# A decoder layer's last steps: the first half's output formed earlier, and three waits of the tensor engine moved

## The chip, the cores and the metric

The kernel runs on all 8 cores of one Trainium2 chip. Each core computes one sequence of 512 tokens by itself; nothing is exchanged between cores. The metric is the device time in microseconds of the slowest core.

The engines of a core are called PE (TensorE, matrix products and transposes), ACT (ScalarE), DVE (VectorE), POOL (GpSimd) and SP (SyncE, which issues DMA transfers). Each works off its own list of instructions in order, and they wait for each other on semaphores. Products land in eight PSUM banks of 128 x 512 float32.

## What is computed

Three blocks, each with a residual and a layer norm (x is 8 x 512 x 256):

```python
x = _layernorm(x + _L0_attn_ref(x, ...))             # gated causal linear attention, 16 heads
x = _layernorm(x + _L0_xattn_ref(x, ctx, ctx, ...))  # cross attention, 16 heads of 16
x = _layernorm(x + _L0_ffn_ref(x, ...))              # ffn: real(ifft(fft(x) @ w)) + bias

# cross attention
score = einsum('bhqd,bhkd->bhqk', qh, kh) / sqrt(hd)
attn = softmax(score)
out = einsum('bhqk,bhkd->bhqd', attn, vh)            # then reshaped, @ W_o + b_o
```

The ffn is linear in x, so the kernel folds both transforms and the weights into one 256 x 256 matrix ("mix") and applies that.

## The kernel before

The 512 tokens are two halves of 256, u = 0 and u = 1, each two tiles of 128. Products that need more precision are made of three matmuls (line 408): each operand is split into a high part, which ACT copies (line 885 for one turned tile), and a low part, which DVE subtracts (line 1097).

**Cross attention** runs in 32 steps n = 4 * grp + kt. A group grp = 0 to 7 is four heads of one half of the queries (0 to 3 are the first half, 4 to 7 the second), kt is a block of 128 keys. In step n PE computes the scores (`scores_by_key`, line 732) into two of the banks PJ0, PJ1, T0, ACT takes the exponential (line 1037), and PE weighs the values of the step before (`weigh(n - 1)`, line 746) into bank OA. After a group's last weighing ACT keeps the sums (`keep_sums`, line 1016), PE turns them back into bank OB (`turn_back`, line 756), and DVE divides by the denominators into `att_out` (`normalise`, lines 1265 and 1267). `turn_back(grp)` stands in step 4 * grp + 6. Bank OB is also used for rows of maxima (line 611), which DVE empties at line 1256.

**Behind the attention of a half** come, for that half:
- `turn_tile(att_out, u, c)`: a 128-column part c of the attention is transposed into S1 or T1 (line 779) and split by ACT and DVE;
- `begin_attention(u)` and `project_turned(u, c)`: the residual (line 766) and the product with W_o go into the sums `X2_SUMS[u]`;
- `norm_statistics`, `scales` and `norm` on DVE (lines 1192 to 1214), with a part of the norm on ACT (line 1028), give x2;
- `turn_tile(acc, u, c)`, the bias (line 761) and the residual of x2, and `mix(u)` into `OUT_SUMS[u]`;
- statistics and norm again, then a store by SP (line 356).

With ACT's part in a scale there are two forms: with a square root on ACT (`root`, line 1022), which needs another table than the exponentials, or by three rounds of iteration on DVE alone.

The order is written out by hand: constants such as `TURN_ATT` name the step at whose end a piece stands, and the loop over `STEPS` on PE, ACT and DVE looks each of them up. The pieces of the first half stand in steps 24 to 30, its mix behind the loop. PE's `claim(bank)` waits until the bank's last user has been emptied; `evacuated_last(OB)` waits for the last claim of OB, whoever made it.

Of the kernel before, what the change touches and what calls it, by code (L numbers as in the profile page):

```python
# [19 lines left out]
def decoder_kernel(nc, x, x_turned, ctx_turned, w_kv, w_vg, w_qk, w_out, w_qo, qk_bias, b_v, b_o, w_fold, f_bias,  # L20
                   consts, wave_table, out):
    T, C = x.shape[1] * P, x.shape[2]
# [9 lines left out]
    NG = 8  # L32
# [4 lines left out]
    with ExitStack() as stack:  # L37
# [208 lines left out]
        TURN_STEPS = {4 * grp + 6: grp for grp in range(NG - 1)}  # L246
        TURN_GATED, PROJECT_GATED, TURN_X1, PROJECT_QUERIES = 0, 2, 4, 5
        SPECTRUM_AT, MIX_AT = 7, 11
        TURN_ATT, PROJECT_ATT, TURN_X2, TURN_FIRST = 24, 26, 30, 29
        KEY_RING = [PJ0, PJ1, T0]  # L250
        QUERY_RING = [S0, S1, T1]
        TURN_BANKS = [S1, T1]
        X2_SUMS = [[(S0, 0), (S0, C)], [(S0, 0), (PJ1, 0)]]
        OUT_SUMS = [[(T0, 0), (T0, C)], [(PJ0, 0), (OA, 0)]]

        def row_unit(k):
            u, rest = divmod(k, 2 * PER_SIDE)
# [42 lines left out]
        def _(sp):  # L300
# [49 lines left out]
            for grp in range(3, NG):  # L350
                stack_maxima(sp, grp, 0)
            for u in range(2):
                sp.wait_ge(normed_by_act, 4 + u)
                if u == 1:
                    sp.wait_ge(out_ready, 1)
                sp.dma_start(out[:, 2 * u:2 * u + 2, :], acc[:, 2 * u:2 * u + 2, :]
                             ).then_inc(stored, 16)
# [36 lines left out]
        def _(pe):  # L394
            uses = dict.fromkeys(BANKS, 0)

            def claim(bank):
                if uses[bank]:
                    pe.wait_ge(evacuated[bank], uses[bank])
                uses[bank] += 1  # L400

            def evacuated_last(*banks):
                for bank in banks:
                    pe.wait_ge(evacuated[bank], uses[bank])

            def three(out, lhs, rhs, start, stop):
                for n, (i, j) in enumerate(((0, 0), (0, 1), (1, 0))):
# [329 lines left out]
            def weigh(n):  # L737
# [11 lines left out]
                if kt == NT - 1:  # L749
                    last.then_inc(full_act[OA], 1)  # L750

            def turn_back(grp):
                pe.wait_ge(evacuated[OA], sums_use[grp])
                claim(OB)
                for i in range(2):
                    last = pe.transpose(ps[OB][:, i * P:(i + 1) * P], oT[:, grp % 2, i * P:(i + 1) * P], ident)  # L756
                last.then_inc(full_dve[OB], 1)

            def add_bias(sums, bias):
                for bank, col in sums:  # L760
                    pe.matmul(ps[bank][:, col:col + C], ones_row[:], bias, start=col == 0, stop=False,
                              skip_group_check=True)

            def add_residual(sums, u, start):
                for i, (bank, col) in enumerate(sums):
                    pe.matmul(ps[bank][:, col:col + C], ident, acc[:, 2 * u + i, :], start=start and col == 0, stop=False,
                              skip_group_check=True)

            def claim_sums(sums):
                for bank in dict(sums):  # L770
                    claim(bank)
# [3 lines left out]
            def turn_tile(src, u, c):  # L775
                bank = TURN_BANKS[c]
                claim(bank)
                for i in range(2):
                    last = pe.transpose(ps[bank][:, i * P:(i + 1) * P], src[:, 2 * u + i, c * P:(c + 1) * P], ident)
                last.then_inc(full_act[bank], 1)  # L780
                turned[c] = bank, uses[bank]
# [11 lines left out]
                for i in range(2):  # L793
                    add_turned(X2_SUMS[u], i, weight(WO), u, c)

            def begin_attention(u):
                pe.wait_ge(biased, u + 1)
                claim_sums(X2_SUMS[u])
                add_residual(X2_SUMS[u], u, True)

            def mix(u):
                for i in range(2):
# [7 lines left out]
            for n, (grp, kt) in enumerate(STEPS):  # L810
                if kt == 0:
                    for m in range(SIDES):
                        pe.wait_ge(mrow_landed[m][grp % 2], 32 * (grp // 2 + 1))
                scores_by_key(n)
                if n in ROWS_AT:
                    scores_by_query(ROWS_AT[n])
                if n > 0:
                    weigh(n - 1)
                if n == SPECTRUM_AT:
                    spectrum()  # L820
                if n in TURN_STEPS:
                    turn_back(TURN_STEPS[n])
                if n in MAXIMA_AT:
                    max_rows(MAXIMA_AT[n], OB)
                if n == MIX_AT:
                    mix_matrix()
                if n == TURN_GATED:
                    turn_gated(LAST, OB)
                if n == PROJECT_GATED:
                    out_project(LAST)  # L830
                if n == TURN_X1:
                    turn_x1(1, T1)
                if n == PROJECT_QUERIES:
                    project_queries(1, T1)
                if n == TURN_ATT:
                    evacuated_last(OB)
                    for c in range(NC):
                        turn_tile(att_out, 0, c)
                if n == PROJECT_ATT:
                    begin_attention(0)  # L840
                    for c in range(NC):
                        project_turned(0, c)
                if n == TURN_X2:
                    pe.wait_ge(x2_ready, 1)
                    for c in range(NC):
                        turn_tile(acc, 0, c)
                if n == TURN_FIRST:
                    evacuated_last(OB)
                    turn_tile(att_out, 1, 0)
            begin_attention(1)  # L850
            project_turned(1, 0)
            weigh(len(STEPS) - 1)
            claim_sums(OUT_SUMS[0])
            add_bias(OUT_SUMS[0], fb_row[:])
            turn_back(NG - 1)
            add_residual(OUT_SUMS[0], 0, False)
            evacuated_last(OB)
            turn_tile(att_out, 1, 1)
            claim_sums(OUT_SUMS[1])
            add_bias(OUT_SUMS[1], fb_row[:])  # L860
            project_turned(1, 1)
            pe.wait_ge(mix_lo_done, 1)
            mix(0)
            pe.wait_ge(x2_ready, 2)
            pe.wait_ge(normed_by_act, 3)
            for c in range(NC):
                turn_tile(acc, 1, c)
            add_residual(OUT_SUMS[1], 1, False)
            mix(1)

        @block.scalar
        def _(act):
# [160 lines left out]
            for n, (grp, kt) in enumerate(STEPS):  # L1033
# [23 lines left out]
                        high_tile(TURN_BANKS[c], 0, c)  # L1057
                if n == TURN_FIRST:
                    high_tile(TURN_BANKS[0], 1, 0)
            act.wait_ge(filled, 5)  # L1060
            act.activation(rs_e[:], eps_col[:], ACT.Sqrt)
            keep_sums(NG - 1)
            high_tile(TURN_BANKS[1], 1, 1)
            root((1,))
            norm((3,), X2_SUMS[1][1:])
            for c in range(NC):
                high_tile(TURN_BANKS[c], 1, c)
            root((0,))
            norm((0, 1), OUT_SUMS[0])
            root((1,))  # L1070
            norm((3,), OUT_SUMS[1][1:])

# [1 line left out]
        def _(dve):  # L1074
# [269 lines left out]
            for n, (grp, kt) in enumerate(STEPS):  # L1344
# [21 lines left out]
                    norm((0, 1), X2_SUMS[0], x2_ready)  # L1366
                if n == TURN_FIRST:
                    low_tile(TURN_BANKS[0], 1, 0)
            normalise(NG - 1)
            low_tile(TURN_BANKS[1], 1, 1)  # L1370
            norm_statistics((1,), X2_SUMS, True)
            scales((1,), True, True)
            norm((2,), X2_SUMS[1], x2_ready)
            norm_statistics((0,), OUT_SUMS, True)
            for c in range(NC):
                low_tile(TURN_BANKS[c], 1, c)
            scales((0,), True, True)
            norm_statistics((1,), OUT_SUMS, True)
            scales((1,), True, True)
            norm((2,), OUT_SUMS[1], out_ready)  # L1380
# [75 lines left out]
```

## Time and profile before

| | us |
|---|---|
| median of 3 runs | 217.32 (215.93 to 221.24) |
| the profiled execution's own time | 216.65 |
| its span on the slowest core (core 6) | 214.9 |
| spans of the eight cores | 211.2 to 214.9 |
| busy in the span: PE | 189.4 (88%) |
| DVE | 141.9 (66%) |
| ACT | 104.4 (49%) |
| POOL | 22.0 (10%) |

The span goes from the first to the last instruction of a core; 1.75 us of the profiled execution's time lie around it. All times below are microseconds from the span's start. Step 24 ends at about 182.8, the last weighing at 198.7, and the last instruction of PE at 209.6. The clock of PE has two levels, shown as 1.00 (2.4 GHz) and 0.50 (1.2 GHz); a mean over a stretch lies between.

### The profile page before, as it was taken

How to read it: one execution, taken by the hardware profiler on the slowest of the kernel's cores; microseconds unless marked ns; L12 is line 12 of the kernel's file. 1: busy time of each engine (PE TensorE's matmuls, PEld its weight loads, DVE VectorE, ACT ScalarE, POOL GpSimd, SP SyncE). 2: the span in 40 equal slices, each digit the busy share in tenths (PEclk: the TensorE clock that was granted, in tenths of full speed). 3: DMA queues.
4: the chain of work that ended last, by engine and by line, in shares of the span. 5: the costliest groups of instructions: out<-in, count | busy, mean ns of one | idle time of the engine just before them, and what ended most of it. 6: DMA issues, size and time to landing. Idle time of an engine off the chain costs nothing.

```text
span 214.9 us, 3909 instructions; the slowest of 8 cores (211.2 to 214.9 us)
## 1 busy us (share of the span) xinstructions
PE 189.4 (88%) x1488; PEld 141.3 (66%) x1488; DVE 141.9 (66%) x340; ACT 104.4 (49%) x211; POOL 22.0 (10%) x40
## 2 busy tenths in 40 slices
PE   0499999999999999999998988698898997989960
PEld 0497998998878989888767945355453443556750
DVE  1258698968398588644956888657377996263383
ACT  3287556636345432542322063535647876568132
POOL 8400000000000000050000101015104111000000
PEclk9999999999999999999999999669999999699999
DMA  5999976369600000072000000006300000000002
GB/s 80 305 174 207 296 232 127 90 84 267 236 0 3 0 0 3 0 119 32 0 0 3 2 0 5 0 2 106 45 0 2 6 2 1 6 0 3 0 0 98
DMA packets 7102, 13.63 MB, mean 63 GB/s; under 512 B 1644, under 2 KB 2732, under 8 KB 7084
## 3 DMA queue, kind: packets, MB, share of 16 engines
q1 hardware_dynamic: 6012, 12.29, 22.2%
q0 software_dynamic: 928, 1.08, 4.4%
q8 instruction: 12, 0.20, 0.5%
q14 instruction: 6, 0.05, 0.1%
q10 hardware_dynamic: 144, 0.00, 0.0%
HBM read 9.57 MB, written 0.52 MB: 47 GB/s over the span
## 4 chain that ended last, share of the span: by engine, by line
PE 69%; DVE 12%; ACT 7%; DMA 6%; issue 3%; SPq 1%; ACTq 0%; DVEq 0%
PE ps_PJ L408 18%; PE ps_T L408 8%; PE ps_OA L746 6%; PE ps_S L603 4%; PE ps_OA L508 3%; DMA wqk_lo<-raw 3%; PE ps_S L461 3%; PE ps_PJ L732 3%; PE ps_OB L508 3%; DMA raw<-in_w_qk 3%; DVE rowmax L1250 3%; PE ps_OB L505 2%; ACT arena L1037 2%; PE ps_T L732 1%; PE ps_OB L756 1%
## 5 line engine op out<-in xcount | busy, mean ns | idle before, releaser
L1250 DVE TENSOR_REDUCE rowmax<-ps_S 128x1 f32<-128x512 f32 x53 | 34.5, 685 | 6.1 <-PE ps_S L603 5.3
L1037 ACT ACTIVATE arena<-ps_PJ 128x512 f32<-128x512 f32 x43 | 24.4, 593 | 17.2 <-PE ps_PJ L732 16.9
L408 PE MATMUL ps_PJ<-ta_hi,wqk_hi 128*128 128x256 f32 x64 | 20.4, 319 | 8.9 <-DVE wqk_lo L1102 8.5
L746 PE MATMUL ps_OA<-arena,v 128*32 128x256 f32 x256 | 21.8, 414 | 0.3 <-ACT arena L1016 0.3
L408 PEld LDWEIGHTS ps_PJ<-ta_hi,wqk_hi 128*128 128x128 f32 x64 | 13.1, 205 | 9.9 <-DVE wqk_lo L1102 8.7
L408 PE MATMUL ps_PJ<-ta_lo,wqk_hi 128*128 128x256 f32 x64 | 18.8, 294 | 0.0
L408 PE MATMUL ps_PJ<-ta_hi,wqk_lo 128*128 128x256 f32 x64 | 18.8, 294 | 0.0
L896 ACT ACTIVATE arena<-ps_PJ 128x512 f32<-128x512 f32 x16 | 9.6, 597 | 15.1 <-PE ps_PJ L408 15.0
L901 ACT ACTIVATE v<-ps_PJ 128x256 f32<-128x256 f32 x14 | 5.4, 385 | 20.7 <-PE ps_PJ L408 20.7
L1108 DVE SCALAR_TENSOR_TENSOR arena<-arena 128x512 f32<-128x512 f32 x16 | 11.1, 691 | 6.2 <-ACT arena L897 6.1
L1037 ACT ACTIVATE arena<-ps_T 128x512 f32<-128x512 f32 x21 | 12.5, 594 | 2.9 <-PE ps_T L732 2.8
L408 PEld LDWEIGHTS ps_PJ<-ta_lo,wqk_hi 128*128 128x128 f32 x64 | 13.2, 206 | 0.0
L408 PEld LDWEIGHTS ps_PJ<-ta_hi,wqk_lo 128*128 128x128 f32 x64 | 13.1, 204 | 0.0
L908 ACT ACTIVATE arena<-ps_T 128x512 f32<-128x512 f32 (+1 forms) x8 | 3.9, 492 | 16.6 <-PE ps_T L473 16.6
L408 PE MATMUL ps_PJ<-wvg_hi,ta_hi 128*128 128x512 f32 x28 | 11.7, 418 | 0.0
L408 PE MATMUL ps_PJ<-wvg_lo,ta_hi 128*128 128x512 f32 x28 | 11.1, 396 | 0.0
L408 PE MATMUL ps_PJ<-wvg_hi,ta_lo 128*128 128x512 f32 x28 | 11.0, 394 | 0.0
L1136 DVE TENSOR_TENSOR arena<-ps_S,ident_mask 128x512 f32<-128x512 f32 x16 | 10.3, 683 | 0.0
L285 POOL DMA_DIRECT2D wqk_hi<-raw x3 | 1.6, 545 | 84.4 <-ACT raw L923 84.4
L746 PEld LDWEIGHTS ps_OA<-arena,v 128*32 128x32 f32 x256 | 5.2, 110 | 7.6 <-issue 5.8
L897 ACT ACTIVATE arena<-ps_PJ 128x512 f32<-128x512 f32 x16 | 9.5, 593 | 0.0
L461 PE MATMUL ps_S<-arena 64*128 64x128 f32 x128 | 9.3, 285 | 0.0
(266 smaller groups left out, 479.8 us busy)
## 6 DMA issues: line engine op xcount, KB each, us to landing
raw<-in_w_vg SPq DMA_DIRECT2D x4, 512.0 KB, 14.4
raw<-in_w_qk SPq DMA_DIRECT2D x3, 512.0 KB, 15.9
raw<-in_w_out SPq DMA_DIRECT2D x4, 256.0 KB, 12.0
raw<-in_w_fold SPq DMA_DIRECT2D x2, 512.0 KB, 10.1
raw<-in_x_turned SPq DMA_DIRECT2D x2, 256.0 KB, 4.8
raw<-in_w_qk SPq DMA_DIRECT2D x2, 256.0 KB, 6.0
raw<-in_ctx_turned SPq DMA_DIRECT2D x1, 512.0 KB, 9.6
raw<-in_w_kv SPq DMA_DIRECT2D x2, 256.0 KB, 12.9
```

The source lines that it names most:

```text
L408: last = pe.matmul(out, lhs[i], rhs[j], start=start and n == 0, stop=stop and n == 2, skip_group_check=True)
L461: last = pe.matmul(ps[SB[h]][:, ch], k1[hd, i % 2, ch], q1[hd, i % 2, ch], start=True, stop=True)
L508: last = pe.matmul(o[:, h * V1:(h + 1) * V1], sT[:, h, ch], v1[:, i % 2, e, 2 * j + h, :], start=False, stop=True, skip_group_check=True)
L603: pe.matmul(ps[bank][:], qs[u][r, j, (t % 2) * P:(t % 2 + 1) * P], ks_of(j, r, slice(0, T)), start=True, stop=True).then_inc(full_dve[bank ...
L732: last = pe.matmul(ps[bank][:, jj * HALF:(jj + 1) * HALF], ks_of(2 * g + jj, r, slice(kt * P, (kt + 1) * P)), qs[u][r, 2 * g + jj, :], sta ...
L746: last = pe.matmul(ps[OA][32 * j:32 * j + 32, 0:HALF], v2[:, kt, 4 * (grp % 4) + j, :], probs[:, n % 2, 2 * m + jj, :], start=(kt == 0), s ...
L896: act.activation(e_part[:, side, :], ps[PJ[side]][:], ACT.Exp)
L897: act.activation(r_part[:, side, :], ps[PJ[side]][:], ACT.Relu).then_inc(elu_halves, 1)
L1037: act.activation(probs[:, n % 2, 2 * m:2 * m + 2, :], ps[bank][:].rearrange("p (h t) -> p h t", h=2), ACT.Exp, scale=QUERY_SCALE).then_inc ...
L1108: dve.scalar_tensor_tensor((q1, k1)[side][:, i % 2, :], e_part[:, side, :], 1.0, r_part[:, side, :], ALU.min, ALU.add).then_inc(evacuated[ ...
L1136: dve.tensor_tensor(sT[:, h, :].rearrange("p (c t) -> p c t", c=4), ps[SB[h]][:].rearrange("p (c t) -> p c t", c=4), causal.unsqueeze(1).t ...
L1250: dve.tensor_reduce(rowmax[:, 4 * u + j // 2, t % 2, at_col:at_col + 1], ps[bank][:], X, ALU.max).then_inc(evacuated[bank], 1)
```

## The change

Five things, all at the end of the kernel. PE's waits on OB ask for the group's own sums (`attention_turned(grp)`) instead of the last claim of OB. The first half's projection moves from step 26 to 25, the turn of its x2 from step 30 to 29 together with bias and residual of its output, and its mix into step 30; DVE forms its scale there by iteration instead of with ACT's root, and ACT applies it right behind the last high tile of the attention. The second half's first turned tile moves from step 29 to 28. Its residual is split into the parts before and after the last weighing, and its first projection stands behind the last `turn_back`. The sums of the second half's x2 lie in PJ1 and T0 instead of S0 and PJ1, those of the first half's output in S0 instead of T0. ACT's table load for the root stands behind `keep_sums(7)`.

```diff
-        TURN_ATT, PROJECT_ATT, TURN_X2, TURN_FIRST = 24, 26, 30, 29
+        TURN_ATT, PROJECT_ATT, TURN_FIRST, TURN_X2, MIX_X2 = 24, 25, 28, 29, 30
-        X2_SUMS = [[(S0, 0), (S0, C)], [(S0, 0), (PJ1, 0)]]
-        OUT_SUMS = [[(T0, 0), (T0, C)], [(PJ0, 0), (OA, 0)]]
+        X2_SUMS = [[(S0, 0), (S0, C)], [(PJ1, 0), (T0, 0)]]
+        OUT_SUMS = [[(S0, 0), (S0, C)], [(PJ0, 0), (OA, 0)]]
...
@@ sync
-                sp.wait_ge(normed_by_act, 4 + u)
+                sp.wait_ge(normed_by_act, 3 + 2 * u)
...
@@ tensor
-            def evacuated_last(*banks):
-                for bank in banks:
-                    pe.wait_ge(evacuated[bank], uses[bank])
+            turned_back = {}
+
+            def attention_turned(grp):
+                pe.wait_ge(evacuated[OB], turned_back[grp])
+
             def turn_back(grp):
                 pe.wait_ge(evacuated[OA], sums_use[grp])
                 claim(OB)
+                turned_back[grp] = uses[OB]
...
-            def begin_attention(u):
+            def begin_attention(u, i):
                 pe.wait_ge(biased, u + 1)
-                claim_sums(X2_SUMS[u])
-                add_residual(X2_SUMS[u], u, True)
+                bank, col = X2_SUMS[u][i]
+                if col == 0:
+                    claim(bank)
+                pe.matmul(ps[bank][:, col:col + C], ident, acc[:, 2 * u + i, :], start=col == 0, stop=False,
+                          skip_group_check=True)
...
                 if n == TURN_ATT:
-                    evacuated_last(OB)
+                    attention_turned(3)
                     for c in range(NC):
                         turn_tile(att_out, 0, c)
                 if n == PROJECT_ATT:
-                    begin_attention(0)
+                    for i in range(2):
+                        begin_attention(0, i)
                     for c in range(NC):
                         project_turned(0, c)
                 if n == TURN_X2:
                     pe.wait_ge(x2_ready, 1)
                     for c in range(NC):
                         turn_tile(acc, 0, c)
+                    claim_sums(OUT_SUMS[0])
+                    add_bias(OUT_SUMS[0], fb_row[:])
+                    add_residual(OUT_SUMS[0], 0)
                 if n == TURN_FIRST:
-                    evacuated_last(OB)
+                    attention_turned(5)
                     turn_tile(att_out, 1, 0)
-            begin_attention(1)
+                if n == MIX_X2:
+                    pe.wait_ge(mix_lo_done, 1)
+                    mix(0)
+            begin_attention(1, 0)
+            weigh(len(STEPS) - 1)
+            begin_attention(1, 1)
+            turn_back(NG - 1)
             project_turned(1, 0)
-            weigh(len(STEPS) - 1)
-            claim_sums(OUT_SUMS[0])
-            add_bias(OUT_SUMS[0], fb_row[:])
-            turn_back(NG - 1)
-            add_residual(OUT_SUMS[0], 0, False)
-            evacuated_last(OB)
+            attention_turned(NG - 1)
             turn_tile(att_out, 1, 1)
             claim_sums(OUT_SUMS[1])
             add_bias(OUT_SUMS[1], fb_row[:])
             project_turned(1, 1)
-            pe.wait_ge(mix_lo_done, 1)
-            mix(0)
             pe.wait_ge(x2_ready, 2)
-            pe.wait_ge(normed_by_act, 3)
+            pe.wait_ge(normed_by_act, 4)
             for c in range(NC):
                 turn_tile(acc, 1, c)
-            add_residual(OUT_SUMS[1], 1, False)
+            add_residual(OUT_SUMS[1], 1)
             mix(1)
...
@@ scalar
+            keep_sums(NG - 1)
             act.wait_ge(filled, 5)
             act.activation(rs_e[:], eps_col[:], ACT.Sqrt)
-            keep_sums(NG - 1)
             high_tile(TURN_BANKS[1], 1, 1)
+            norm((0, 1), OUT_SUMS[0])
             root((1,))
             norm((3,), X2_SUMS[1][1:])
             for c in range(NC):
                 high_tile(TURN_BANKS[c], 1, c)
-            root((0,))
-            norm((0, 1), OUT_SUMS[0])
             root((1,))
             norm((3,), OUT_SUMS[1][1:])
...
@@ vector
                 if n == TURN_FIRST:
                     low_tile(TURN_BANKS[0], 1, 0)
+                if n == MIX_X2:
+                    norm_statistics((0,), OUT_SUMS, False)
+                    scales((0,), False, True)
             normalise(NG - 1)
             low_tile(TURN_BANKS[1], 1, 1)
             norm_statistics((1,), X2_SUMS, True)
             scales((1,), True, True)
             norm((2,), X2_SUMS[1], x2_ready)
-            norm_statistics((0,), OUT_SUMS, True)
             for c in range(NC):
                 low_tile(TURN_BANKS[c], 1, c)
-            scales((0,), True, True)
             norm_statistics((1,), OUT_SUMS, True)
             scales((1,), True, True)
             norm((2,), OUT_SUMS[1], out_ready)
```

## Rows read from the trace of the kernel before

**Rows 1.** The chain of waits of the page, share of the span by engine

```profile
PE 69%; DVE 12%; ACT 7%; DMA 6%; issue 3%; SPq 1%; ACTq 0%; DVEq 0%
```

**Rows 2.** Stretch of two cores: length, PE busy, granted clock, DMA share, GB/s

```profile
core 4: us, PE busy (x), PEclk, DMA share, GB/s
181.00:189.00 8.00, 7.15 (x74) 1.00 0.02 4
...
core 6: us, PE busy (x), PEclk, DMA share, GB/s
181.00:189.00 8.00, 6.57 (x45) 0.79 0.02 4
```

**Rows 3.** Timeline of PE, core 6: start, us, instruction, idle before and releaser

```profile
182.22 0.44 PE L779 MATMUL ps_S<-ident_mask,spare 128*128 128x128 f32 x2 [1.27 <-DVEq L1258]
...
186.30 1.65 PE L766 MATMUL ps_S<-acc,ident_mask 128*128 128x256 f32 x4
...
190.56 0.35 PE L732 MATMUL ps_T<-wqk_lo,ks_rest 50*128 50x256 f32 x1 [0.20 <-ACT arena L1037]
```

**Rows 4.** Timeline of PE, core 4, the same steps

```profile
180.12 0.44 PE L779 MATMUL ps_S<-ident_mask,spare 128*128 128x128 f32 x2 [1.27 <-DVEq L1258]
...
185.63 0.50 PE L732 MATMUL ps_PJ<-wqk_lo,ks_rest 50*128 50x256 f32 x4
...
186.90 0.35 PE L732 MATMUL ps_T<-wqk_lo,ks_rest 50*128 50x256 f32 x1 [0.21 <-ACT arena L1037]
```

**Rows 5.** The chain in order of time, core 6: start, us on the chain, what

```profile
187.95 1.41 PE ps_S L408 x12
...
193.58 0.43 PE ps_PJ L732 x4
194.01 0.57 PE ps_OA L746 x8
194.58 0.37 PE ps_OB L756 x2
...
198.73 1.06 PE ps_T L761 x4
...
200.15 0.86 PE ps_T L766 x4
```

**Rows 6.** Timeline of DVE, core 6: statistics, norms of x2, normalising of a group

```profile
189.40 0.76 DVE L1192 BATCH_NORM_STATS2 bn<-ps_S 128x6 f32<-128x256 f32 x2 [2.32 <-PE ps_S L408]
...
192.64 0.99 DVE L1214 TENSOR_SCALAR acc<-ps_S,mv,rs_y 128x256 f32<-128x256 f32 x2
...
195.00 0.21 DVE L1265 RECIPROCAL rsum<-ps_OB 128x8 f32<-128x8 f32 x1 [0.53 <-PE ps_OB L756]
195.24 0.29 DVE L1267 TENSOR_TENSOR spare<-ps_OB,rsum 128x128 f32<-128x128 f32 x1
```

**Rows 7.** Timeline of ACT, core 6: table load, last sums, a high tile

```profile
196.96 1.28 ACT L1061 ACT_TABLE_LOAD   x1
...
198.79 0.39 ACT L1016 ACTIVATE arena<-ps_OA 128x256 f32<-128x256 f32 x1 [0.34 <-PE ps_OA L746]
...
206.53 0.38 ACT L885 ACTIVATE tb_hi<-ps_S 128x256 fp32r<-128x256 f32 x1 [0.55 <-PE ps_S L779]
```

**Rows 8.** Timeline of PE, core 6, behind the last weighing

```profile
200.85 0.38 PE L779 MATMUL ps_T<-ident_mask,spare 128*128 128x128 f32 x2
...
204.27 0.28 PE L408 MATMUL ps_T<-mix_hi,tb_lo 128*128 128x256 f32 x1
206.08 0.41 PE L779 MATMUL ps_S<-ident_mask,acc 128*128 128x128 f32 x2 [1.54 <-DVEq L1217]
...
207.95 0.39 PE L408 MATMUL ps_PJ<-mix_hi,tb_hi 128*128 128x256 f32 x1 [0.38 <-DVE tb_lo L1097]
```

**Rows 9.** Timeline of DVE, core 6: the low tile ahead of the last mix

```profile
207.48 0.42 DVE L1097 TENSOR_TENSOR tb_lo<-ps_S,tb_hi 128x256 fp32r<-128x256 f32 x1
```

**Rows 10.** Core 6 earlier: PE's longest wait near a clock fall, and a stretch

```profile
135.95 1.39 PE L603 MATMUL ps_S<-ks_rest,wqk_hi 48*128 48x512 f32 x2 [1.97 <-DVE rowmax L1250]
...
142.00:143.00 1.00, 1.00 (x4) 0.50 0.00 0
```

More of the change, by code:

```diff
@@ L762, in add_bias, with add_residual @@
                               skip_group_check=True)
-            def add_residual(sums, u, start):
+            def add_residual(sums, u):
                 for i, (bank, col) in enumerate(sums):
-                    pe.matmul(ps[bank][:, col:col + C], ident, acc[:, 2 * u + i, :], start=start and col == 0, stop=False,
+                    pe.matmul(ps[bank][:, col:col + C], ident, acc[:, 2 * u + i, :], start=False, stop=False,
                               skip_group_check=True)
```

## The prediction, made before the changed kernel had run

> **What bounds the kernel now.** I read the page first, then the timeline of each engine from 180 us on, then the chain of waits, then clock and cores. The chain of what ended last is 69% TensorE (PE), 12% VectorE (DVE) and 7% ScalarE (ACT) [rows 1], but the three do not take turns evenly. Up to the last weighing, PE is the busy one. From there to the end the chain changes hands: attention sums, statistics, scale, norm, turn, mix, statistics, norm, store. Three things matter here.
>
> First, PE waits 1.27 us before the turn of the first half's attention in step 24, released by DVE's row of maxima [rows 3]. Core 4 has the same wait [rows 4].
>
> Second, behind that wait the granted clock falls to its lower level (1.2 GHz) on some cores: over 181 to 189 us the mean is 0.79 on core 6 and 1.00 on core 4 [rows 2]; cores 1, 2, 3, 6 and 7 show 0.79, the others 1.00. From the turn of step 24 to the scores of step 28, core 6 takes 190.56 - 182.22 = 8.34 us [rows 3] and core 4 takes 186.90 - 180.12 = 6.78 [rows 4]. They do the same work, so this one fall costs 1.56 us. The slowest core, which sets the time, has paid it.
>
> Third, the first half's mix is free today. It ends with the matmul at 204.27, after which PE is still idle for 1.54 us until the second half's x2 is normalised, at 206.08 [rows 8].
>
> **The change, part by part.**
>
> *The wait in step 24 goes.* Step 24 now asks only for the normalising behind turn_back(3), which is long past, not for the row of maxima that was just put into OB. PE's wait began at 182.22 - 1.27 = 180.95 [rows 3]. The two turned tiles take about 0.5 (one is 0.38 long, and they overlap [rows 8]), so step 25's scores start at 181.5. ACT is not in the way: its two copies for these tiles no longer wait either. Scores take 0.43 and weighing 0.57 [rows 5], so weigh(24) ends at 182.5.
>
> *The first half's residual and projection move from step 26 to 25.* Residual 0.86, twelve matmuls 1.41 [rows 5]: they end at about 184.75, against 189.36 before (187.95 + 1.41). Before, 1.27 of that was the wait and 1.56 the clock.
>
> *What this does on DVE's queue.* DVE works in the order of the steps. The statistics and norms of x2 now stand in step 25, ahead of normalise(5) in step 26; before, normalise(5) went first. The chain starts 0.04 behind the projection (189.40 against 189.36), so at 184.9 with the hand-over's spread. It takes 192.64 - 189.40 = 3.24 up to the norms, 0.99 for the norms [rows 6], and I allow 0.25 for the hand-over behind them. So normalise(5) starts at 189.4 and, at 195.24 + 0.29 - 195.00 = 0.53 [rows 6], ends at 189.95. Its result is wanted by turn_tile(att_out, 1, 0), which the change moves from step 29 to 28. PE on its side: step 26 starts at 184.8, turn_back(5) adds 0.37 [rows 5] beside the 1.0 of scores and weighing, step 27 starts at 186.15. Steps with nothing added are 1.27 apart, the last 0.21 of it a wait for ACT's exponentials (185.63 to 186.90 [rows 4]). Step 28 starts at 187.4 and its weighing ends at 188.45. PE then stands until 190.05: **a new wait of 1.6 us**, in place of the 1.27 that was removed. Behind it on PE's queue is all the rest of the kernel; ACT runs dry after step 28's exponentials. I reckon the bounds of this wait at 1.2 (hand-overs all short) and 1.9.
>
> *First half's output in steps 29 and 30.* Step 29: scores and weigh(28) end at 191.35, and the two turns of x2 start at about 191.5, since S1 has to pass through ACT and DVE first. Turns 0.5, bias 1.06, residual 0.86 [rows 5]: 193.95. Step 30: scores, weighing, turn_back(6) 1.3, then the mix, 1.4: 196.65. Of this the bias was on PE before too; residual and mix are 2.3 us in a stretch where PE is the bound. Step 31's scores and weigh(30) 1.0, half a residual 0.43: 198.1. The last weighing waits for ACT's exponentials until 198.4 and ends at 199.0, against 198.09 + 0.57 = 198.66 before (ACT's keeping of the sums came at 198.79 [rows 7]; it now comes at 199.1).
>
> *Around the last weighing.* The other half residual hides the keeping of the sums, and the six matmuls of project_turned(1, 0), 0.7, now hide normalise(7). That hiding is worth 0.7 on PE, but DVE sets the time: the first output's statistics start when the mix is done, at 196.85, take 3.24 and a further small operation of 0.2, so normalise(7) can't start before 200.3. It ends at 200.85 and the turn of tile (1, 1) starts at 200.95, against 200.85 [rows 8]. **Sum up to this turn: +0.1.** ACT's table load of 1.28 [rows 7] moves behind the keeping of the sums: it ends at about 200.8 and the small root at 201.05, before the tile is there for ACT at 201.3. I cost it at nothing; with that cover gone it would cost up to 1.5. The first half's output norms on ACT (about 1.0, as DVE's 0.99 for two tiles) fit between that tile's copy and the second half's variance; nothing waits for them.
>
> *The tail.* DVE no longer has the first output's statistics between the second half's norm and its low tiles. The low tile that started at 207.48 [rows 9] waited for them; ACT's part was there at 206.53 + 0.38 = 206.91 [rows 7]. PE has its residual until 207.4, so mix(1) starts at about 207.45, not 207.95 [rows 8]: **-0.5**. All behind it moves along. The first half is stored 7 us earlier; its transfer was over before the last one began, so I give this nothing (bounds 0 and -0.2).
>
> At the full clock the sum is 216.65 - 0.5 + 0.1 = 216.25, against the profiled execution's own 216.65 (span 214.9 and 1.75 around it). The median of the runs is 217.32, 0.67 above it.
>
> *The clock.* That sum has used up the 1.56 that core 6 lost; whether the clock stays up is the question. In the middle the new wait is 1.6, after waits for ACT of 0.2 in step 27. The trace has this wait of 1.27 in step 24, after which five of eight cores fell, and one of 1.97 at 135.95 [rows 10], after which core 6 fell too. 1.6 lies between. So I expect the slowest core to fall again: +1.56. In the tail the filler is gone: the old mix ended at 206.08 - 1.54 = 204.54 and took 1.41, so PE now ends project_turned(1, 1) at about 203.1 and has nothing until 206.2, **3.1 us idle** where it was 1.54. That is longer than any wait followed by a fall above, while 1.54 and 0.38 [rows 8] were not followed by one. After it come two turns, the residual and the mix, about 2.7 us of PE work, now on the path. Bounds for a fall there: 0.9 (clock back early) and 2.2 (residual 0.86 and mix 1.36 doubled). I take 1.5, near the 1.56 of the fall that has a price.
>
> The Trainium skill ("TensorE: Matmul & The Clock Gate", section "HAM oscillation — how this bites in real kernels") has a rule of thumb for how long an idle gap must be before the clock is throttled, and all gaps here are shorter than it. By that rule no fall would come and the time would be 216.25. The trace does not agree, since 1.27 was enough on five cores; I keep that outcome as a rival.
>
> **Sum: 216.25 + 1.56 + 1.5 = 219.3 us**, 0.9% over the median.
>
> **Rivals.**
> A, one fall only: middle or tail, 217.8. For it: three cores did not fall after 1.27. Against: the slowest of eight cores counts, and eight cores meet each wait at different moments.
> B, no fall: 216.25, so not slower than before. It needs all the cores that matter to stay up through 1.6 and 3.1 us of idle.
> C, the low clock lasts twice as long in the middle. After the wait at 135.95 core 6 is still at 0.50 at 142 [rows 10]. That adds another 1.6: 220.9, and with the 0.67 between profiled run and median 221.5. From 221.7 on the result is slower by over 2%, so one hidden price more (the table load's cover gone) decides it.
> D, the new wait in step 28 isn't there: the order on DVE would have to cost less than I think. Then 1.5 less and no fall in the middle: 216.25 - 1.5 + 1.5 = 216.25 with a fall in the tail, 214.75 without.
>
> **Chances.** Forecast 0.47, A 0.25, B 0.11, C 0.12, D 0.05. The range goes from 216.2 (B) to 221.5 (C with the median's distance), which leaves out part of C and of D and the spread of the runs. What a measurement of this kernel can tell from no change is about 2%, that is 213.0 to 221.7: faster 0.03 (D with a gain more), same 0.84, slower 0.13 (C with a price more).
>
> **What would show it.** In the timeline: step 24's turn without a wait; a wait of PE of about 1.6 before the turn of tile (1, 0), released by DVE's normalise; the mix into S0 inside step 30; normalise(7) starting directly behind the first output's scale; an idle stretch of PE of about 3 us before the last two turns; mix(1) directly behind its residual. In the clock: 0.5 to 0.6 in stretches around 190 to 194 and 206 to 209 on the slowest core. Wrong would be: no wait in step 28 (DVE's order), the clock at 1.00 in the tail, or a turn of tile (1, 1) more than 1 us before 200.85.

## The result, and the profile after

| | before | after |
|---|---|---|
| median of the runs beside each other, us | 218.45 | 223.74 |
| ratio, 95% interval | | 1.032 (1.022 to 1.041) |
| span of the slowest core, profiled execution | 214.9 (core 6) | 221.6 (core 3) |
| spans of the eight cores | 211.2 to 214.9 | 217.3 to 221.6 |

The changed kernel is slower by 3.2%. The chip has a slower state in some executions whatever the kernel, and the ratio leaves them out (it sets 223.1 to 224.07 against 215.93 and 217.32), while the medians hold one such execution after and two before. The prediction was 219.3, range 216.2 to 221.5, with 0.13 on slower by over 2%. So it was wrong in size and in class.

The timeline of PE after the change, on core 3: start, length, instruction, and in brackets the idle time before it with its releaser. First the middle:

```profile
181.91 0.38 PE L781 MATMUL ps_S<-ident_mask,spare 128*128 128x128 f32 x2
...
188.53 0.35 PE L728 MATMUL ps_T<-wqk_lo,ks_rest 50*128 50x256 f32 x1 [0.21 <-ACT arena L1045]
...
191.06 0.44 PE L781 MATMUL ps_S<-ident_mask,spare 128*128 128x128 f32 x2 [1.46 <-DVE spare L1274]
...
191.86 0.90 PE L742 MATMUL ps_OA<-arena,v 128*32 128x256 f32 x8
...
193.74 2.07 PE L763 MATMUL ps_S<-fb_row,ones_row 1*128 1x256 f32 x4
195.74 2.08 PE L768 MATMUL ps_S<-acc,ident_mask 128*128 128x256 f32 x4
197.75 0.79 PE L728 MATMUL ps_PJ<-wqk_lo,ks_rest 50*128 50x256 f32 x4
198.47 1.08 PE L742 MATMUL ps_OA<-arena,v 128*32 128x256 f32 x8
199.48 0.69 PE L758 MATMUL ps_OB<-ident_mask,arena 128*128 128x128 f32 x2
```

Step 24's turn at 181.91 has no wait any more [rows 3]. In its place stands a wait of 1.46 us in step 28, ahead of the turn of tile (1, 0), released by DVE's normalise. Behind it, with the clock down, products take 1.7 to 1.9 times as long. From start to start the bias takes 2.00 (193.74 to 195.74) where it took 1.06, scores and weighing 0.72 and 1.01 where they took 0.43 and 0.57 on the chain [rows 5].

Then the tail of the same core:

```profile
206.56 0.44 PE L781 MATMUL ps_T<-ident_mask,spare 128*128 128x128 f32 x2
206.93 0.69 PE L763 MATMUL ps_PJ<-fb_row,ones_row 1*128 1x256 f32 x2
207.47 0.59 PE L763 MATMUL ps_OA<-fb_row,ones_row 1*128 1x256 f32 x2
...
211.84 0.41 PE L781 MATMUL ps_S<-ident_mask,acc 128*128 128x128 f32 x2 [2.89 <-DVEq L1224]
...
214.17 0.41 PE L404 MATMUL ps_PJ<-mix_hi,tb_lo 128*128 128x256 f32 x1
```

PE is idle for 2.89 us where it was 1.54 [rows 8], and the mix behind it runs at 0.41 a matmul where full speed shows 0.28.

DVE on core 3 around the new wait, and around the last group:

```profile
185.98 0.76 DVE L1199 BATCH_NORM_STATS2 bn<-ps_S 128x6 f32<-128x256 f32 x2 [1.75 <-PE ps_S L404]
...
189.23 0.99 DVE L1221 TENSOR_SCALAR acc<-ps_S,mv,rs_y 128x256 f32<-128x256 f32 x2
190.47 0.21 DVE L1272 RECIPROCAL rsum<-ps_OB 128x8 f32<-128x8 f32 x1 [0.24 <-DVE acc L1221]
190.71 0.29 DVE L1274 TENSOR_TENSOR spare<-ps_OB,rsum 128x128 f32<-128x128 f32 x1
...
205.91 0.16 DVE L1217 SCALAR_TENSOR_TENSOR rs_m<-mv,rs_y 128x2 f32<-128x2 f32 x1
205.98 0.20 DVE L1272 RECIPROCAL rsum<-ps_OB 128x8 f32<-128x8 f32 x1
```

Statistics and norms of x2 stand ahead of normalise(5), which starts at 190.47 though PE's sums had been in OB since 187.3. The same happens to normalise(7): it starts at 205.98, and the last operation of the first output's scale at 205.91.

The clock on core 3 in equal stretches: length, PE busy, granted clock, DMA share, GB/s:

```profile
188.00:192.00 4.00, 2.33 (x30) 1.00 0.00 0
192.00:196.00 4.00, 4.00 (x17) 0.51 0.00 0
196.00:200.00 4.00, 4.00 (x19) 0.50 0.00 0
200.00:204.00 4.00, 4.00 (x27) 0.71 0.01 4
204.00:208.00 4.00, 3.95 (x27) 1.00 0.00 0
208.00:212.00 4.00, 1.11 (x9) 1.00 0.17 66
212.00:216.00 4.00, 4.00 (x19) 0.57 0.00 0
```

There is one fall in each of the two places. The first one is long: PE had its lower level (1.2 GHz) there for 10.2 us on cores 0, 1, 3 and 4 and for 6.8 us on the other four. Before the change five cores had it for 3.4 us behind step 24's turn and three not at all.

**The 6.7 us between the two profiled spans, piece by piece**, core 6 before and core 3 after, by PE's timeline:

| stretch | before | after | difference |
|---|---|---|---|
| start to where step 24's turn could start | 180.95 | 181.91 | +0.96 |
| from there to the turn of tile (1, 1) | 19.90 | 24.65 | +4.75 |
| to the first turn of the second half's x2 | 5.23 | 5.28 | +0.05 |
| to the end of PE | 3.52 | 4.50 | +0.98 |
| to the end of the span | 5.30 | 5.26 | -0.04 |

The first line lies ahead of all that was changed. It differs from core to core and from execution to execution (that turn starts between 177.8 and 182.1 in this one), and says nothing of the change. The second line is the result.

### The profile page after: what moved, and what is told of

It is laid out like the page before. It is cut to its first block, busy times and chain, and to the rows that moved or that the text cites. A ratio compares the mean times of both kernels' runs of the same rounds, so it can differ in the third digit from the quotient of the medians.

```text
span 221.6 us, 3913 instructions; the slowest of 8 cores (217.3 to 221.6 us)
## 1 busy us (share of the span) xinstructions
PE 195.7 (88%) x1488; PEld 144.9 (65%) x1488; DVE 142.8 (64%) x346; ACT 104.1 (47%) x210; POOL 22.0 (10%) x40
## 3 DMA queue, kind: packets, MB, share of 16 engines
q1 hardware_dynamic: 6012, 12.29, 20.5%
## 4 chain that ended last, share of the span: by engine, by line
PE 62%; DVE 15%; DMA 11%; ACT 5%; issue 4%; SPq 2%; ACTq 0%; DVEq 0%
PE ps_PJ L404 14%; DMA raw<-in_w_qk 8%; PE ps_OA L742 6%; PE ps_T L404 6%; PE ps_S L599 4%; PE ps_OA L504 3%; PE ps_S L457 3%; DMA wqk_lo<-raw 3%; PE ps_OB L504 3%; PE ps_PJ L728 3%; DVE rowmax L1257 2%; PE ps_OB L501 2%; PE ps_S L404 2%; DVE bn L1199 2%; SPq L304 1%
## 5 line engine op out<-in xcount | busy, mean ns | idle before, releaser
L404 PE MATMUL ps_PJ<-ta_lo,wqk_hi 128*128 128x256 f32 x64 | 18.9, 296 | 0.0
L1143 DVE TENSOR_TENSOR arena<-ps_S,ident_mask 128x512 f32<-128x512 f32 x16 | 10.2, 681 | 0.0
## 6 DMA issues: line engine op xcount, KB each, us to landing
raw<-in_w_qk SPq DMA_DIRECT2D x3, 512.0 KB, 17.2
```

What stands on the lines that cost most here:

```text
L404: last = pe.matmul(out, lhs[i], rhs[j], start=start and n == 0, stop=stop and n == 2, skip_group_check=True)
L1143: dve.tensor_tensor(sT[:, h, :].rearrange("p (c t) -> p c t", c=4), ps[SB[h]][:].rearrange("p (c t) -> p c t", c=4), causal.unsqueeze(1).t ...
```

## The experiments

The theory after this reading: DVE's order makes a wait in step 28, the wait brings a fall of the clock, and the low clock, not the moved work, is most of the loss. The rival: residual, bias and mix in steps 29 and 30 are what costs, and the clock would fall by them alone. All runs were timed beside the kernel before, in three series: e1 to e4, e5 to e8 and e9 to e12, with medians of the kernel before of 217.40, 216.92 and 217.31. The changed kernel was in none of them; it has its own series of four executions, and its ratio is known to 1% either way. So a difference of medians to it is good to about 2 us, and the stretches of the traces say more. The table gives for each kernel the median, the ratio with its interval, and from its trace the stretch M, from step 24's turn to the turn of tile (1, 1), and the stretch E, from the first turn of the second half's x2 to PE's end, over the eight cores.

| kernel | us | ratio | M | E |
|---|---|---|---|---|
| before | | 1 | 17.1 or 18.6 (and 1.27 ahead) | 3.5 |
| after | 223.74 | 1.032 (1.022 to 1.041) | 23.1 to 24.7 | 4.5 to 5.4 |
| e1_own_sums | 214.49 | 0.989 (0.986 to 0.991) | 17.2 | 3.5 |
| e2_fill_middle | 219.44 | 1.010 (1.008 to 1.013) | 20.1 | 4.4 to 5.4 |
| e3_fill_tail | 221.41 | 1.019 (1.015 to 1.024) | 23.1 to 24.7 | 3.0 |
| e4_fill_both | 217.74 | 1.001 (0.999 to 1.004) | 20.1 | 3.0 |
| e5_first_29 | 218.17 | 1.004 (1.000 to 1.007) | 18.9 (one core 20.5) | 4.3 to 5.4 |
| e6_bias_rows | 219.29 | 1.012 (1.007 to 1.018) | 19.7 or 21.25 | 4.5 |
| e7_first_29_fill_tail | 216.60 | 0.999 (0.995 to 1.002) | 18.9 | 3.0 |
| e8_before_fill_24 | 215.54 | 0.994 (0.991 to 0.998) | 17.1 (and 1.27 ahead) | 3.5 |
| e9_fill_one_row | 223.48 | 1.031 (1.026 to 1.037) | 23.2 to 24.7 | 4.2 to 4.6 |
| e10_own_sums_rows | 215.65 | 0.993 (0.990 to 0.996) | 17.1 | 3.5 |
| e11_rows_first_29_fill_tail | 216.28 | 0.996 (0.993 to 1.000) | 18.5 | 3.0 |
| e12_normalise_first | 223.10 | 1.024 (1.018 to 1.030) | 20.4 to 23.6 | 4.4 to 5.3 |

### The wait and the fall, each taken away in the middle and in the tail

e2 keeps PE busy in the wait of step 28, with products that nobody reads; e3 does so in the tail; e4 does both.

```diff
+            def fill(bank, times):
+                for n in range(times):
+                    three(ps[bank][:, 0:C], [h[:, n % NC, 0:P] for h in tb], [h[:, n % NC, :] for h in weight(WO)],
+                          True, True)
...
                 if n == TURN_FIRST:
+                    pe.wait_ge(evacuated[T1], uses[T1])
+                    fill(T1, 4)
                     attention_turned(5)
...
             project_turned(1, 1)
+            fill(OB, 8)
             pe.wait_ge(x2_ready, 2)
```

> The changed kernel with 12 matmuls whose product nobody reads (1.4 us at the full clock) into T1, ahead of the turn of tile (1, 0) in step 28, where PE waits 1.46 us for DVE's normalise(5). Theory (the wait brings the fall, and the low clock costs the time): PE's clock is 1.00 from 185 to 205 us, the stretch from the turn of tile (1, 0) to the last turn of x2 shrinks from 19.3 to 20.8 us to about 16.2, and the time drops by 3.1 to 4.6 us, to 219 to 220.5. Rival (the work in the steps is what costs): the same or 0.1 us more, 223.7, clock low all the same.

> The changed kernel with 24 matmuls whose product nobody reads (2.8 us at the full clock) into OB, behind the second half's last projection, where PE is idle for 2.89 us until x2 is there. Theory: the clock stays at 1.00 through the last two turns, the residual and the mix; from the last turn of x2 to the end 8.3 us instead of 9.76, so 1.45 us less: about 222.3. Rival (the low clock in the tail is left over from the middle or comes anyway): no change, 223.7.

> Both fillers together. Theory: the gains add up, 4.6 to 6.1 us less than the changed kernel: 217.7 to 219, about the time before, and what is left against it is the moved work. Rival (one fall only moves to another wait): 220 or more.

e2 came to 219.44, 4.3 us under the changed kernel, e3 to 221.41, 2.3 under it, e4 to 217.74, 6.0 under it. e3's 2.3 is more than the 1.45 expected, and its trace shows the expected 1.5. PE did more work in all three and waited for the same events: in e2, too, the turn of tile (1, 0) starts 9.2 us behind step 24's turn. Core 5 of e2, in the stretch that was at half clock before:

```profile
188.00:192.00 4.00, 3.93 (x38) 1.00 0.00 0
192.00:196.00 4.00, 3.98 (x31) 1.00 0.01 4
```

No core of e2 or e4 shows a low clock between step 24's turn and the tail. The tail of e3 and e4 has no fall either, and stretch E is 3.0 us in e4 against 4.5 after and 3.5 before. PE on core 2 of e4, at the turns of step 24, of tile (1, 1) and of x2:

```profile
182.10 0.38 PE L781 MATMUL ps_S<-ident_mask,spare 128*128 128x128 f32 x2
...
202.17 0.44 PE L781 MATMUL ps_T<-ident_mask,spare 128*128 128x128 f32 x2
...
207.44 0.41 PE L781 MATMUL ps_S<-ident_mask,acc 128*128 128x128 f32 x2 [0.17 <-DVEq L1232]
```

M is 202.17 - 182.10 = 20.07 here. So the low clock is 4.6 us of M on the slowest core (24.65 - 20.07) and 1.5 us of E. The theory's numbers for the stretches hold, and the rival falls.

### The new wait by itself

e5 turns tile (1, 0) one step later, as late as before the change.

```diff
-        TURN_ATT, PROJECT_ATT, TURN_FIRST, TURN_X2, MIX_X2 = 24, 25, 28, 29, 30
+        TURN_ATT, PROJECT_ATT, TURN_FIRST, TURN_X2, MIX_X2 = 24, 25, 29, 29, 30
```

> The changed kernel with one constant changed: the turn of tile (1, 0) stands in step 29 behind the turns of x2 (as late as before the change), not in step 28. Theory (DVE's order makes the wait in step 28, the wait brings the fall, and the fall is what costs): step 29 begins when normalise(5) is about done, so no wait over 0.3 us is left on PE in the middle; the 1.46 us and the 3.1 to 4.6 us of low clock go; the fall in the tail stays: 217.5 to 219. Rival (the bias, the residual and the mix in steps 29 and 30 are light or badly placed work that brings the low clock by itself): clock low from about 190 on all the same, 222 or more.

218.17, 5.6 us under the changed kernel by one constant. No core has a wait over 0.3 us in the middle, and seven don't fall there; their M is 18.9, 1.15 shorter than with the wait filled (20.07). Core 0 fell all the same, for 3.4 us from 191.7 on, M 20.5. What stands ahead of that fall is the bias, a product with one row, so on this core the rival's fall did come without the wait:

```profile
190.37 1.13 PE L763 MATMUL ps_S<-fb_row,ones_row 1*128 1x256 f32 x4
191.42 1.83 PE L768 MATMUL ps_S<-acc,ident_mask 128*128 128x256 f32 x4
```

In the tail all eight fall as in the changed kernel, but five of them for 6.8 us, where only core 6 did.

e12 gives DVE its old order instead.

```diff
-                if n == PROJECT_ATT:
+                if n == PROJECT_ATT + 1:
                     norm_statistics((0,), X2_SUMS, False)
```

> The changed kernel with DVE's order as before the change: the statistics and norms of x2 stand behind normalise(5), while PE still projects in step 25. Theory (DVE's order makes the wait of step 28): that wait goes, but x2 is ready about 1.7 us later, so that PE waits 0.5 to 1.2 us in step 29 before it turns x2. With the one-row bias right behind that wait, falls still come on most cores: 221 to 223.5. Rival (DVE's order has no part in it): the wait of 1.46 us in step 28 is still there.

PE on core 0 of e12:

```profile
191.22 0.44 PE L781 MATMUL ps_S<-ident_mask,spare 128*128 128x128 f32 x2
...
194.55 0.41 PE L781 MATMUL ps_S<-ident_mask,acc 128*128 128x128 f32 x2 [1.69 <-DVE tb_lo L1104]
...
195.18 2.07 PE L763 MATMUL ps_S<-fb_row,ones_row 1*128 1x256 f32 x4
```

The wait of step 28 is gone, so DVE's order did make it. But a wait of 1.69 us stands in step 29, released by the low tile that now queues behind the norms on DVE; 0.5 to 1.2 had been expected. Seven of eight cores fell in the middle, and the time is 223.10. Between projection and turn of x2 DVE needs its 3.25 us and 0.99 us in either order. While the turn of tile (1, 0) stands in step 28, the order only chooses which wait shows them; with that turn one step later (e5) neither shows.

### Why the low clock lasted so long: one-row products

In the changed kernel the bias, a product with one row (`ones_row` times `fb_row`), starts 2.7 us behind the end of the wait (193.74), and takes 2.07 us at the low clock. e6 forms it with 128 rows.

```diff
-        fb_row, ones_row = sb("fb_row", [1, C]), sb("ones_row", [1, P])
+        fb_row, ones_row = sb("fb_row", [P, C]), sb("ones_row", [1, P])
...
-            pool.dma_start(fb_row[:], f_bias.unsqueeze(0)).then_inc(rows_landed, 16)
+            pool.dma_start(fb_row[:], f_bias.partition_broadcast(P)).then_inc(rows_landed, 16)
...
-                    pe.matmul(ps[bank][:, col:col + C], ones_row[:], bias, start=col == 0, stop=False,
+                    pe.matmul(ps[bank][:, col:col + C], ident, bias, start=col == 0, stop=False,
```

> The changed kernel with the bias of the output formed by a product with 128 rows (identity times a bias laid out on all partitions) instead of one with 1 row. The wait of 1.46 us and the fall behind it stay. Question: why the low clock of the middle lasts 10.2 us on four of eight cores and 6.8 on the others, where it lasted 3.4 before. If the one-row product of 2.07 us inside the low stretch keeps the clock down, it comes back one step of 3.4 us earlier: 3.4 or 6.8 us low on every core, and the slowest core gains 1.5 to 1.9 us, 222 or less. If not, the low stretches are 6.8 and 10.2 us as before and only the shorter product shows, 0.2 to 0.4 us: 223.3.

219.29, 4.5 us under the changed kernel, more than was expected. PE on core 3 of e6:

```profile
191.70 0.44 PE L781 MATMUL ps_S<-ident_mask,spare 128*128 128x128 f32 x2 [1.47 <-DVE spare L1274]
...
193.63 1.03 PE L763 MATMUL ps_S<-fb_row,ident_mask 128*128 128x256 f32 x4
194.49 1.03 PE L768 MATMUL ps_S<-acc,ident_mask 128*128 128x256 f32 x4
```

The wait is the same, 1.47, and five of eight cores don't fall at all in the middle (M 19.7). The other three fall for 3.4 us (M 21.25). So the wait alone isn't what took the changed kernel down for 6.8 to 10.2 us; wait and one-row product did it together.

How long the clock stays low goes with how early it falls. In the changed kernel, e3 and e9 together, the 14 cores whose clock fell within 1.1 us of the start of the turn of tile (1, 0) had it low for 10.2 us, and the other ten, which fell 1.3 to 2.7 us behind it, for 6.8. In e6 the three cores that fell did so at 0.8 to 1.2 us, for 3.4. The changed kernel's cores 2, 5 and 7 fell 2.1 to 2.6 us behind the turn, when the one-row bias had begun (2.0 behind it), and no core of e6 fell that late. This fits a wait that brings the early falls and a one-row bias that brings the late ones and lengthens the early ones; one profiled execution of e6 does not show it.

e9 is the cross-check: PE busy in the wait as in e2, but with one-row products.

```diff
                 if n == TURN_FIRST:
+                    pe.wait_ge(evacuated[T1], uses[T1])
+                    for cols in (C, C, P):
+                        pe.matmul(ps[T1][:, 0:cols], ones_row[:], fb_row[:, 0:cols], start=True, stop=True,
+                                  skip_group_check=True)
                     attention_turned(5)
```

> The changed kernel with PE kept busy in the 1.46 us wait of step 28 as in e2_fill_middle, but with products of one row (1.3 us, three matmuls nobody reads) instead of 128 rows. If time on the engine is what keeps the clock up, no core falls, as in e2_fill_middle: about 219.5. If a one-row product counts for the clock about as idle time does (which e6_bias_rows suggests), the falls of the changed kernel come back on most cores, 6.8 to 10.2 us long: 222.5 to 224.

Core 4 of e9, first PE's timeline, then clock by stretches:

```profile
188.76 1.35 PE L859 MATMUL ps_T<-fb_row,ones_row 1*128 1x256 f32 x6
190.30 0.44 PE L781 MATMUL ps_S<-ident_mask,spare 128*128 128x128 f32 x2 [0.19 <-DVE spare L1278]
...
191.10 1.05 PE L742 MATMUL ps_OA<-arena,v 128*32 128x256 f32 x8
```

```profile
188.00:192.00 4.00, 3.81 (x32) 0.90 0.00 0
192.00:196.00 4.00, 4.00 (x14) 0.50 0.00 0
196.00:200.00 4.00, 4.00 (x21) 0.50 0.02 4
200.00:204.00 4.00, 4.00 (x32) 0.82 0.00 0
```

PE is busy 3.81 of 4.00 us and falls all the same. All eight cores fell, five for 10.2 us and three for 6.8, and the time is 223.48, that of the changed kernel. Against e2 only the filler differs, but by more than its rows: three plain float32 products here, twelve products of split operands there. The number of rows is changed by itself in e6, where the type stays float32.

### One part of the change alone, and the fall in the kernel before

e1 is the kernel before with the waits for the group's own sums.

```diff
                 if n == TURN_ATT:
-                    evacuated_last(OB)
+                    attention_turned(3)
...
                 if n == TURN_FIRST:
-                    evacuated_last(OB)
+                    attention_turned(5)
...
-            evacuated_last(OB)
+            attention_turned(NG - 1)
             turn_tile(att_out, 1, 1)
```

> The kernel before with one part of the change alone: PE waits for the group's own sums in OB instead of OB's last claim. Nothing else is moved. Theory (wait and clock): the wait of 1.27 us in step 24 goes, and with it the fall of the clock behind it that cost 1.56 us on five cores; DVE's order is as before, so no new wait comes in step 29. The slowest core gains 1.3 to 2.8 us: 0.98 to 0.99 of the time before. Rival (the moved PE work is what makes the changed kernel slow, the clock falls at some other place anyway): 1.27 is gained and another fall follows, about 0.995.

214.49, ratio 0.989 (0.986 to 0.991): faster than both kernels. On all eight cores M is 17.2 with nothing ahead of it, and none falls until PE has ended. That is 19.9 - 17.2 = 2.7 us less than on the cores that fell before and 1.1 less than on the others. The wait of 1.27 gives back only 1.1, as step 26's scores now wait 0.43 for ACT instead of 0.21.

e8 is the kernel before with 9 such unread matmuls in step 24's wait; the wait stays.

```diff
                 if n == TURN_ATT:
+                    evacuated_last(T1)
+                    fill(T1, 3)
                     evacuated_last(OB)
```

> The kernel before with 9 unread matmuls (1.05 us at the full clock) in step 24's wait of 1.27 us. The wait for the row of maxima stays, PE is only kept busy in it. Theory: no core falls at 182 to 188 us, the slowest core loses the 1.56 us that the fall cost: about 215.9, 0.993. Rival (the fall on five of eight cores has to do with the steps' own work): five cores fall still, 217.4.

215.54, ratio 0.994, and no core falls at 182 to 188: M is 17.1 on all eight. The cores that fell before had 18.6, so the fall's price of 1.56 us holds.

### What the moved work costs

> The changed kernel with the turn of tile (1, 0) in step 29 and the filler of 24 unread matmuls in the tail: neither the wait in the middle nor any fall. What is left against e1_own_sums (214.5), which has no fall near the end either, is the moved work: residual and mix, 2.3 us on PE's path in steps 29 and 30, less 0.7 for the projection now hidden behind normalise(7), less 0.5 in the tail. Theory: 215.5 to 216.5, which is not faster than e1_own_sums. Rival (without its falls the moved work pays): under 214.5.

> The changed kernel with every cost taken away that was found: bias with 128 rows, the turn of tile (1, 0) in step 29, the filler in the tail. No wait and no fall. Theory (the moved residual and mix are on PE's path): 216.6 less 0.4: about 216.2, over e10_own_sums_rows by 2. Rival: at or below e10_own_sums_rows.

> e1_own_sums (the kernel before with the waits for the group's own sums) and the bias with 128 rows. There is no fall left near the end for it to avoid, so only the shorter products show: twice 0.2 us on PE's path, 0.4 less than e1_own_sums: about 214.1. Rival (the one-row bias costs more than its length there): 213.5 or less.

These three are combinations of the edits above: e7 is e5 with e3's filler, e11 is e7 with e6's bias, e10 is e1 with e6's bias. In e7 no wait is over 0.3 us and nothing falls in these stretches, and it is at the time of before, 216.60. Its M is 18.9 against 17.2 in e1 and its E 3.0 against 3.5: the moved work costs 1.7 us, the freed DVE gives back 0.5. That is 1.2 net, while the medians of the two series are 2.1 apart; the rest isn't explained.

e11 is at 216.28, as expected, with M 18.5. But it was to be 2 us over e10, beside which it was timed, and is 0.6 over it. By the traces it is 1.0: M 18.5 against 17.1, E 3.0 against 3.5. So the moved work costs about 1 us net, with the falls taken away, and is no gain.

e10 is a miss: 215.65 where 214.1 was expected. The stretch did shrink, from 17.2 to 17.1, and the whole way to PE's end by 0.17 us, not 0.4: of the two pairs of bias products the first gets 0.1 shorter and the second 0.2, of which less than 0.1 arrives. That the median is above e1's may come from ahead of these products: in its profiled execution step 24's turn starts at up to 183.0 us, in that of e1 at up to 181.4. The edit also loads the bias onto 128 partitions at the start, and a cost of that isn't excluded. The two were not timed beside each other, so I can't say that e10 is slower; it is no gain that can be seen.

## Why the prediction was wrong, point by point

- **Wait in step 24 gone, step 25 earlier: right.** The turn has no wait, and from it to the scores of step 28 core 3 takes 6.6 us (181.91 to 188.53); 187.4 from 180.95, 6.45, was predicted.
- **A new wait in step 28 from DVE's order: right.** 1.6 predicted, bounds 1.2 to 1.9; 1.46 measured on all eight cores.
- **normalise(7) set by the first output's statistics: right.** It starts 0.07 us behind the start of the scale's last operation.
- **The sum at the full clock up to the turn of tile (1, 1), +0.1: right.** 20.0 was reckoned, and e4, without a fall, shows 20.07.
- **The tail, -0.5 at the full clock: right.** E is 3.0 against 3.5 in e4 and e7. **Idle time of 3.1 us and a fall worth 1.5 there: right**; the wait is 2.89, and E is 4.5 in the changed kernel against 3.0 in e4. On core 6, not the slowest, it is 5.35, a fall worth 2.35 and outside the bounds. The 1.5 was taken because it lay near another fall's price, which is in part luck.
- **The clock in the middle, "+1.56": this is the step that failed.** That it would fall was right, and all eight cores did. The term was mis-sized: 1.56 was taken over from the fall before, as if a fall had one price. It measured 4.6 on the slowest core and 3.1 on the cores with the shorter stretch. What differed was how long the clock stayed low: 3.4 us cost 1.56, 6.8 us cost 3.1, 10.2 us cost 4.6, each time a little under half. With 4.6 in its place the sum is 216.25 + 4.6 + 1.5 = 222.35; the rest, up to the execution's own 223.4, is the later start of step 24 (+0.96).
- **Rival C had the direction and too little of it.** It let the low clock last twice as long, 0.12 and 220.9. Four cores did that; on the other four, the slowest among them, it lasted three times as long. The wait at 135.95, after which the clock stayed low until 143, was in view [rows 10], and the price was still taken from the cheaper fall. What I didn't ask was which work PE would be doing while the clock was low: there the change puts the one-row bias. With 128 rows (e6) the same wait brings three cores down for 3.4 us and five not at all.
- The price of moving the mix out of the tail was seen as "2.3 us in a stretch where PE is the bound"; net of what is hidden before the turn of tile (1, 1) it is 1.7 (e7 against e1), less the 0.5 of the tail.

The rule of thumb of the Trainium skill ("TensorE: Matmul & The Clock Gate", section "HAM oscillation — how this bites in real kernels") would have let gaps of this length pass, and the trace does not agree, since all eight cores fell behind 1.46 and 2.89 us. The Trainium skill ("TensorE: Matmul & The Clock Gate", section "What's actually happening") has the clock set by how busy PE has been recently. Busy time as the profile counts it doesn't decide here, since core 4 of e9 was busy 3.81 of 4.00 us and fell, and core 3 of e6 was not down with a gap of 1.47.

Open is why an early fall lasts 10.2 us and a later one 6.8 on cores of the same execution. They do the same work and differ in when the fall meets it; no run here sets that moment. The fall in the tail was removed only by filling, not by another order of work.

## What to carry to other kernels

A piece of work that sits in another engine's wait isn't free to move: here the mix kept PE at its clock in the tail, and its place there was worth 1.5 us beside its own length. Before moving one, write down which waits the move opens on the engine that loses it and which queue the moved statistics are put into, and price a fall of the clock by the work that will stand behind it, not by an earlier fall. Of several edits that come together, try the smallest alone: three changed waits gave 0.989, the whole gave 1.032.

## What the runs showed of the hardware that was not expected

- Float32 products with one row did not keep the clock up here. 1.3 us of them in the wait of step 28 (e9) left all falls as with an idle engine, 223.48; 1.4 us with 128 rows (e2) took all of those in the middle away, 219.44. And changing only the bias from one row to 128, both in float32, took 4.5 us off (e6), of which about 0.4 is the shorter products (M 19.7 against 20.07, both without a fall).
- Adding work made the kernel faster: e4 has 36 more matmuls than the changed kernel and takes 6.0 us less.
